# Experts of a mixture layer on one core: who splits the weights, when rows and results are turned, and how result rows lie in DRAM

## What was changed

The low parts of the weights of experts 2 to 7 are subtracted by VectorE: two experts while it waits for the products that make the row list, two behind the gates, one in each of the steps 0 and 1. GpSimd's gathers of the experts 0, 2, 4 and 6 wait for them (their destinations hold unsplit weights). The rows of expert e+1 are split in step e, ahead of the hidden parts of expert e; TensorE turns the rows of the experts 0 and 1 before the first products, and in each step turns rows first and turns the results of the expert before ahead of `second`. Results are taken two steps behind and not three. Result rows of one partition lie side by side in DRAM, so the target list is computed another way (one more operation ahead of the gathers' list, others behind it). An Exp of one column is run in the block before.

```diff
 # block before (attention_output)
+            pool.memset(ro.warm[:, 0:1], 0.0).then_inc(warm_zeroed, 1)
...
+            act.wait_ge(warm_zeroed, 1)
+            act.activation(ro.warm[:, 1:2], ro.warm[:, 0:1], ACT.Exp)
 # experts: sync
-                    of = scr["back"][L * w:L * (w + 1), :].rearrange("(i p) d -> p i d", p=P)
+                    of = scr["back"][L * w:L * (w + 1), :].rearrange("(p i) d -> p i d", p=P)
 # experts: gpsimd
-            for e in range(2, NE):
-                pool.wait_ge(w_hi_ready, e - 1)
-                ew.pool_lo(pool, e, ew.unsplit(e, er)).then_inc(w_lo_ready, 1)
             def fetch(e):
+                if e % 2 == 0:
+                    pool.wait_ge(w_lo_ready, e // 2 + 1)
...
-            pool.wait_ge(w_lo_ready, NE - 2)
             pool.wait_ge(source_ready, 1)
 # experts: scalar
+            upper_rows(0)
             for e in range(NE):
-                upper_rows(e)
-                if e >= 2:
-                    take_y(e - 2)
+                if e + 1 < NE:
+                    upper_rows(e + 1)
                 hidden(e)
-            take_y(NE - 2)
+                if e:
+                    take_y(e - 1)
             take_y(NE - 1)
 # experts: vector
+            dve.tensor_scalar(spare[:, :], ro.spare, float(NT - 1), None, ALU.add)
...
+            def weights_lo(e):
+                dve.wait_ge(w_hi_ready, e - 1)
+                ew.lo_of(dve, e, ew.unsplit(e, er)).then_inc(w_lo_ready, 1)
+
+            weights_lo(2)
+            weights_lo(3)
             dve.wait_ge(list_mm, 1)
             link(dve.tensor_copy(found[:, :], ps_t[:, 0:n]))
+            link(dve.scalar_tensor_tensor(out=place_of[:, :], in0=found[:, :], scalar=float(NT), in1=ps_t[:, n:2 * n],
+                                          op0=ALU.mult, op1=ALU.add))
...
             dve.tensor_scalar(source[:, :], second_of[:, :], 1.0, 0.0, ALU.subtract, ALU.max).then_inc(source_ready, 1)
+            link(dve.tensor_scalar(found[:, :], found[:, :], L + 0.5, float(L - NT), ALU.is_ge, ALU.mult))
+            link(dve.tensor_tensor(found[:, :], found[:, :], place_of[:, :], ALU.add))
...
             def lower_rows(e):
+                if e:
+                    dve.wait_ge(h_lo_ready, e)
                 dve.wait_ge(h_hi_ready, e + 1)
...
+            weights_lo(4)
+            weights_lo(5)
+            lower_rows(0)
             for e in range(NE):
-                lower_rows(e)
-                if e >= 3:
-                    take_rows(e - 3)
+                if e + 1 < NE:
+                    lower_rows(e + 1)
                 lows(e)
-            for e in range(NE - 3, NE):
+                if e < 2:
+                    weights_lo(6 + e)
+                else:
+                    take_rows(e - 2)
+            for e in range(NE - 2, NE):
                 take_rows(e)
 # experts: tensor
             turn_rows(0)
+            turn_rows(1)
             hidden(0)
-            turn_rows(1)
             for e in range(NE):
+                if e + 2 < NE:
+                    turn_rows(e + 2)
                 if e + 1 < NE:
                     hidden(e + 1)
-                if e + 2 < NE:
-                    turn_rows(e + 2)
-                second(e)
                 if e:
                     turn_y(e - 1)
+                second(e)
             turn_y(NE - 1)
```

More of the change, by code:

```diff
@@ L1294, in beside @@
                 if u in (7, 8):
-                    ew.pool_lo(pool, u - 7, ew.raw[u - 7])
+                    ew.lo_of(pool, u - 7, ew.raw[u - 7])
                 if u == 9:
@@ L1521, in __init__ @@
         self.g2 = sb("g2", [P, 1])
+        self.warm = sb("warm", [P, 2])
         self.be2 = sb("be2", [P, 1])
@@ L1565, in attention_output @@
         wr_zeroed = sem("wr_zeroed")
+        warm_zeroed = sem("warm_zeroed")
         logits_T_ready = sem("logits_T_ready")
@@ L1685, in scalar_hi, with lo_of @@
         return act.activation(w2[:, :, :], raw[1], ACT.Copy)
-    def pool_lo(self, pool, e, raw):
+    def lo_of(self, eng, e, raw):
         for k, all_of in ((0, (slice(None),) * 2), (1, (slice(None),) * 3)):
             hi, lo = self.part[e]["hi"][k][all_of], self.part[e]["lo"][k][all_of]
-            ins = pool.tensor_tensor(lo, raw[k], hi.bitcast(F32), ALU.subtract)
+            ins = eng.tensor_tensor(lo, raw[k], hi.bitcast(F32), ALU.subtract)
         return ins
@@ L1744, in experts @@
         found = sb("found", [P, N_SLOT_COL])
+        place_of = sb("place_of", [P, N_SLOT_COL])
+        spare = sb("spare", [P, N_SLOT_COL])
         second_of = sb("second_of", [P, N_SLOT_COL])
@@ L1958, in _ @@
                                       of.to_broadcast([P, NT // 4, P]), ALU.is_equal).then_inc(unit_ready, 1)
+            def weights_lo(e):
[3 more added lines that the diff above has]
+            weights_lo(3)
             dve.wait_ge(list_mm, 1)
             link(dve.tensor_copy(found[:, :], ps_t[:, 0:n]))
+            link(dve.scalar_tensor_tensor(out=place_of[:, :], in0=found[:, :], scalar=float(NT), in1=ps_t[:, n:2 * n],
+                                          op0=ALU.mult, op1=ALU.add))
             link(dve.scalar_tensor_tensor(out=found[:, :], in0=ps_t[:, n:2 * n], scalar=float(P), in1=found[:, :],
                                           op0=ALU.mult, op1=ALU.add))
-            dve.scalar_tensor_tensor(out=empty[:, :], in0=found[:, :], scalar=0.5, in1=ro.spare, op0=ALU.is_lt, op1=ALU.mult)
+            dve.scalar_tensor_tensor(out=empty[:, :], in0=found[:, :], scalar=0.5, in1=spare[:, :], op0=ALU.is_lt, op1=ALU.mult)
             link(dve.tensor_scalar(second_of[:, :], found[:, :], L + 0.5, -float(L), ALU.is_ge, ALU.mult))
@@ L1967, in _ @@
             dve.tensor_scalar(source[:, :], second_of[:, :], 1.0, 0.0, ALU.subtract, ALU.max).then_inc(source_ready, 1)
-            dve.scalar_tensor_tensor(out=target[:, :], in0=empty[:, :], scalar=-1.0, in1=found[:, :],
+            link(dve.tensor_scalar(found[:, :], found[:, :], L + 0.5, float(L - NT), ALU.is_ge, ALU.mult))
+            link(dve.tensor_tensor(found[:, :], found[:, :], place_of[:, :], ALU.add))
+            dve.scalar_tensor_tensor(out=target[:, :], in0=empty[:, :], scalar=-float(NT), in1=found[:, :],
                                      op0=ALU.add, op1=ALU.add).then_inc(target_ready, 1)
```

## The program it belongs to

```python
logits = x @ wr; probs = softmax(logits)
top1 = argmax(probs); top2 = argmax(where(m1 > 0, -inf, logits))
loc1 = cumsum(m1) - 1;  loc2 = cumsum(m2) - 1 + m1.sum(0)     # place of a row in its expert, kept if < C
buf = zeros((8, C, 128)); buf[top1, s1] = x; buf[top2, s2] = x
h = relu(einsum('ecd,edf->ecf', buf, w1) + b1)                # w1 128 x 512 for each expert
y = (einsum('ecf,efd->ecd', h, w2) + b2) * 0.8                # w2 512 x 128
return g1 * y[top1, s1] + g2 * y[top2, s2]                    # gates g1, g2 from probs
```

## Where the time went without the edit

| | |
|---|---|
| measured, median of 3 | 1128.18 us |
| profiled execution, its own time | 1129.53 us |
| its span | 1127.7 us |
| granted TensorE clock, mean of the span | 0.924 |
| busy: TensorE, VectorE, ScalarE, GpSimd | 933.6, 904.5, 741.0, 264.7 us |

### One profiled run, no edit

One profiled execution on the slowest core, in us unless ns is written; L12 is line 12 of the kernel. 1 busy time (PEld: TensorE's weight loads), 2 busy tenths in 40 slices (PEclk: granted clock), 3 DMA queues, 4 the chain that ended last, 5 costly groups with the idle time before them and its releaser, 6 DMA issues. The chain is left out here.

```text
span 1127.7 us, 16367 instructions
## 1 busy us (share of the span) xinstructions
PE 933.6 (83%) x5597; PEld 477.4 (42%) x5597; DVE 904.5 (80%) x1274; ACT 741.0 (66%) x1372; POOL 264.7 (23%) x551
## 2 busy tenths in 40 slices
PE   4889997287899999999999999999999994237840
PEld 2689796142333333333333333333333332135630
DVE  5876676577799999999999999999999964754636
ACT  4742432456788888888888888888888883306741
POOL 1400000247352112122111111111111111517660
PEclk9989999589999999999999999999999997557985
DMA  6123030122112212212212212211211114202214
GB/s 156 52 64 116 1 78 1 52 113 90 33 32 42 47 33 52 55 34 51 55 35 50 54 35 51 54 36 40 46 35 30 18 18 99 80 9 52 46 43 113
DMA packets 74474, 59.16 MB, mean 52 GB/s; under 512 B 50127, under 2 KB 66679, under 8 KB 71799
## 3 DMA queue, kind: packets, MB, share of 16 engines
q1 hardware_dynamic: 69084, 52.74, 19.1%
q0 software_dynamic: 2080, 4.20, 1.6%
q10 hardware_dynamic: 3228, 1.18, 0.6%
HBM read 33.58 MB, written 10.49 MB: 39 GB/s over the span
## 5 line engine op out<-in xcount | busy, mean ns | idle before, releaser
L1374 DVE TENSOR_REDUCE at_maxes<-ps_m 128x1 f32<-128x1024 f32 x512 | 604.0, 1210 | 44.5 <-PE ps_m L1452 39.2
L1329 ACT ACTIVATE at_prob<-ps_s 128x512 f32<-128x512 f32 x1008 | 520.6, 605 | 110.9 <-PE ps_s L1437 110.8
L1452 PE MATMUL ps_m<-so_k,so_q 64*128 64x512 f32 x1024 | 408.2, 465 | 5.1 <-DVEq L1406 4.2
L1437 PE MATMUL ps_s<-so_q,so_k 64*128 64x512 f32 x1008 | 368.3, 444 | 26.3 <-ACT at_prob L1329 11.8
L1437 PEld LDWEIGHTS ps_s<-so_q,so_k 64*128 64x128 f32 x1008 | 167.1, 184 | 320.4 <-ACT at_prob L1329 296.9
L1468 PE MATMUL ps_o<-at_prob,so_v 128*32 128x512 f32 x2048 | 273.6, 606 | 0.0
L1452 PEld LDWEIGHTS ps_m<-so_k,so_q 64*128 64x128 f32 x1024 | 169.5, 185 | 49.3 <-DVE at_maxes L1374 29.4
L1251 POOL TENSOR_TENSOR so_neg_parts<-at_neg,at_zeros 128x4 fp32r<-128x4 f32 x64 | 12.9, 202 | 508.2 <-DVE at_neg L1380 508.2
L1468 PEld LDWEIGHTS ps_o<-at_prob,so_v 128*32 128x32 f32 x2048 | 40.3, 108 | 65.1 <-ACT at_prob L1329 44.9
L455 ACT ACTIVATE hy_buf_b<-hy_ps 128x512 f32<-128x512 f32 x24 | 18.1, 752 | 52.3 <-PE hy_ps L699 34.0
L1394 DVE RECIPROCAL at_den<-at_whole 64x64 f32<-64x64 f32 x64 | 35.1, 548 | 21.1 <-POOL at_whole L1260 19.3
(11 more groups left out here) (324 smaller groups left out, 1096.2 us busy)
## 6 DMA issues: line engine op xcount, KB each, us to landing
at_groups<-at_o_out SPq DMA_DIRECT2D x256, 32.0 KB, 2.1
so_k<-scr_k SPq DMA_DIRECT2D x30, 256.0 KB
so_q<-scr_q SPq DMA_DIRECT2D x60, 128.0 KB
so_q<-at_neg_T SPq DMA_DIRECT2D x256, 1.0 KB
hy_m_fwd<-in_c_fwd_dram SPq DMA_DIRECT2D x1, 2112.0 KB, 7.9
hy_m_inv_i<-in_c_inv_dram SPq DMA_DIRECT2D x1, 2112.0 KB, 8.2
hy_spec_re<-hy_spec_re SPq DMA_DIRECT2D x2, 1056.0 KB, 7.1
hy_spec_im<-hy_spec_im SPq DMA_DIRECT2D x2, 1056.0 KB, 11.8
```

The source lines that it names most:

```text
L1329: act.activation(prob[n % 3][:, BANK * j:BANK * (j + 1)], score_bank(n * CHUNK + j), ACT.Exp)\
L1374: dve.tensor_reduce(maxes[:, t % NT, half:half + 1], ps_m[:, half, :], AX.X, ALU.max).then_inc(max_done, 1)
L1437: pe.matmul(score_bank(at), k_op[b][0:TILE_ROWS, P * k:P * (k + 1)], q_op[b][0:TILE_ROWS, BANK * c:BANK * (c + 1)], start=True, stop=True)\
L1452: ins = pe.matmul(ps_m[:, c // 2, BANK * (c % 2):BANK * (c % 2 + 1)], q_op[h % G][rows, P * i:P * (i + 1)], k_op[h % G][rows, BANK * c:BAN ...
```

## Timing with the edit

Run time went down by 1.6%.

The changed kernel took 1110.43 us (median of 4, 1108.42 to 1111.56) against 1128.32 us for the kernel before on the same chips; the ratio is 0.9837, 95% interval 0.9819 to 0.9855. That is 17.9 us less, where 1108 us with a range of 1104 to 1113 was forecast.

| stretch | before | after | difference |
|---|---|---|---|
| start to the first operation of routing | 967.92 | 967.70 | -0.22 |
| routing, to the first gather | 40.50 | 29.38 | -11.12 |
| first gather to first scatter | 41.30 | 41.94 | +0.64 |
| first scatter to last scatter | 48.20 | 39.92 | -8.28 |
| last scatter to the end | 29.78 | 29.86 | +0.08 |

What follows compares the result with a forecast made beforehand. Three stretches behind attention, each bounded by another engine: VectorE in routing, GpSimd's queue in the experts once rows are split ahead, then the tail; 10.3 + 0.5 - 0.2 + 8 + 1.5 = 20.1 us, so 1108 us, range 1104 to 1113.

Steps and rivals of the forecast that it cites:

- Routing: VectorE's operations beside GpSimd's subtractions: 15.8 us from the first slow one to the last operation's start, 5.5 undisturbed, 10.3 us gained.
- The Exp table and the list: Ahead of the row list: early Exp table load takes 0.5 us off, one more linked operation costs 0.2 us.
- The expert steps: Split a step ahead, a step goes from 8.04 to 6.64 us; GpSimd's queue then binds, some 8 us net gained.
- some 10 less 2.5: TensorE's products end some 10 us sooner, less 2.5 us for turning expert 1 before the first products.
- The tail: Contiguous result rows land sooner: the second quarter's 0.56 us wait goes, perhaps 1 us of the first; 1.5 us in the sum.
- The way to slower: TensorE stays at half clock, a step takes 12.5 us, last results some 29 us later, about 1145 us; slower 0.02.

## Afterwards

### Why the prediction came out as it did

The change made the kernel 17.9 us faster (1128.32 to 1110.43 us; ratio 0.9837, 0.9819 to 0.9855). Two causes carry it: the small VectorE operations of routing no longer run beside GpSimd's subtractions, and with the rows split a step ahead GpSimd's scatters no longer wait for results. Both are shown by undoing them alone: with the low weight parts back on GpSimd the kernel took 1120.77 us, with the old order of the expert steps 1120.86 us. These two losses add up to 20.7 us, more than the gain, since in the old order the weight subtractions on VectorE lie on the path. The forecast was 1108 us, the sum of five terms.

- **Routing, 10.3 us forecast, 10.55 measured.** The step said that VectorE's small operations are slow only because GpSimd subtracts beside them, 1.25 us for a 128x128 tensor_tensor that takes 0.29 otherwise. After the change they take 0.29, and the stretch is 5.22 us instead of 15.77; with the subtractions given back to GpSimd it was 15.75 again. What was slow is selective: reductions took 0.29 us with or without GpSimd, while 128x128 operations with two operands in SBUF took 0.91 to 1.37 us and copies 1.12 to 1.17 us (a copy of 128x16 takes 0.17 alone). Three additions with two operands, of 128x240, 128x224 and 128x192, were not slowed (0.39, 0.38 and 0.34 us). Each starts within 0.01 us of a subtraction of GpSimd, and those three subtractions took 1.47 to 1.50 us, the other nine 1.26 to 1.32: there GpSimd was the one that took longer. The Trainium skill states a rule for this in "SBUF — State Buffer", section "Who interferes with whom": a VectorE instruction with two SBUF inputs contends with a GpSimd instruction that reads SBUF, a VectorE instruction in a two-port mode, which a copy can enter, contends with GpSimd too, whichever issues first keeps the shared ports for its whole instruction while the other is blocked, and tensor_reduce does not contend. The traces agree with that rule.
- **The Exp table and the list, 0.5 less 0.2 forecast.** The load of the Exp table, 1.28 us, now ends ahead of routing. From the first operation of routing to the first maximum of the probabilities it took 2.53 us before (967.92 to 970.45) and 1.92 after, 0.6 less; the added linked operation of the row list took 0.19 us. Both held, though no run undid either alone.
- **The expert steps, 8 us forecast, 8.28 measured.** The step said that the rows split ahead shorten a step from 8.04 to 6.64 us, but that GpSimd's queue then binds, so that only its waiting for results is gained. A step became 6.40 us; the first scatter to the last took 39.92 us where it took 48.20; the scatters' wait for results went from 9.4 us to none, of which 1.2 us came back as ordinary gaps. Leaving out 4 of the 24 products of a step changed nothing (1109.58 us), and leaving out 4 of the 32 gathers took 5.0 us off by the medians (1105.46) and 4.2 us in the trace. Counted from the first gather, the copy of the last results starts 11.0 us sooner than before (68.1 for 79.1 us), where some 10 less 2.5 had been forecast. The queue turns 7.6 us of that into time, and the rest is slack: the scatters of these results now begin 9.9 us behind the start of the copy, where it was 6.6. The split ahead is what did it: with the results turned and taken as late as before, the kernel took 1111.09 us.
- **The tail, 1.5 us forecast, nothing measured.** This is the step that failed: "contiguous result rows should land sooner; the 0.56 us wait of the second quarter goes, and perhaps 1 us of the first". The wait stayed, 0.56 us, the second quarter began 6.64 us behind the first read issue where it was 6.46, and the last scatter to the end took 29.86 us after 29.78. With only the old layout put back the kernel took 1110.23 us. The reads moved 2.10 MB in 4224 packets before and in 1152 after, and landed no sooner. The Trainium skill's "DMA: Bandwidth & Descriptors", section "Specifications", puts the smallest piece for full rate at 512 B; the pieces of before had that size, and that nothing was gained agrees with it. The term was argued from the wait that a DMA ended, with no row that showed piece size as its cause.
- **A term that was left out.** The gathers up to the first scatter take 0.64 us more than before (41.94 for 41.30, mean 1006 ns for 986). With the low parts back on GpSimd, or the steps in the old order, they take 41.2 to 41.3 us; in the four traces with both parts and all gathers, 41.9 to 42.4. The traces name the instruction. In the eight of them 61 of 244 gathers took over 0.97 us (the first of each trace left aside); each of the 61 began 0.02 to 0.51 us after VectorE had begun a 128x512 subtraction with both operands in SBUF, and no gather that began 0.06 to 0.51 us after one was short. While the gathers run, VectorE makes 19 such subtractions in the kernel before, 24 with either part undone, and 32 in the changed kernel. No run changed this alone.
- **The way to slower did not come.** It was feared that TensorE stays at half clock with its start moved. Its granted clock was 0.50 of full (1.2 GHz) up to 1009 us, just ahead of the first products, 0.69 on average over the next 6 us (1009 to 1015, TensorE busy for 5.1 of them), and 1.00 (2.4 GHz) from then to the end of its work. Before, it was 0.50 until 1020 us, 0.76 from there to 1034.5, and 1.00 behind, up to 1083.

The terms as the traces have them, with a start 0.2 us earlier, are 0.2 + 11.1 - 0.6 + 8.3 - 0.1 = 18.9 us, the difference of the spans. Against the forecast sum of 20.1 us that is 1.2 less: 1.6 in the tail and 0.6 in the gathers are missing, and 0.5 in routing, 0.3 in the scatters and 0.2 ahead of it all are gained. So part of the closeness is luck, as these errors partly cancel. The medians differ by 17.9 us, 1.0 less than the spans, with runs of the changed kernel 3.1 us apart.

### What to carry to other kernels

Look at what the engine next door does while a chain of small operations runs: here 16 us of dependent VectorE work were 10 us of waiting for GpSimd, and the trace shows it as long instructions, not as idle time. Where a step gets shorter on the compute engines, ask at once which serial queue comes next: 64 indirect DMAs, 1.30 us on average from one issue to the next, took 81.9 us under these experts, and with four products fewer in each step they took 82.2. Look at the smallest margin and not only at the last one: the results were ahead of their scatters by 5.4 us at the least, and with four gathers left out by 1.6, so shortening the queue much further would bring the waiting for results back (an estimate from these margins). A wait that a DMA ends is no evidence that its pieces are too small.

### What the runs showed of the hardware that was not expected

- One of two changes that look independent can make the other free: the low weight parts cost VectorE about 1.3 us in each of the first two expert steps. With the rows split in their own step these steps took 10.2 us, where they took 9.0 and 8.9 in the kernel before; with the rows split ahead, no scatter waited for a result.
- GpSimd and VectorE slowed each other in both directions: beside GpSimd's subtractions a 128x128 VectorE operation took 1.25 us and not 0.29, and a gather that GpSimd issued just after the start of a VectorE subtraction took up to 1.48 us and not 0.94.
- The first quarter of the result rows was combined 3.59 and 3.68 us behind the first read issue with 512 B pieces, and 3.76 to 4.34 us behind it in six traces with 2 KB pieces: the longer pieces became useful later, if anything. The second quarter made that even (6.46 and 7.15 us with the short pieces, 6.46 to 7.19 with the long ones).
